# A vision-transformer tower on one core: the shifted image's two loads on two queues, one patch copy on ScalarE, small vectors in another order

## What was changed

ScalarE issues only the first load of the shifted image and GpSimd the second, as its first instruction, each with a semaphore of its own. ScalarE loads its table early and makes the patches of the image that is shifted sideways, which VectorE did. The two loads of gamma go from ScalarE's queue to GpSimd's, ahead of GpSimd's regrouping; the three loads of biases go behind it. On VectorE the copy of the identity and the zeroing of `projw` move behind the patches, and the splitting of the biases moves behind the normalisation of the second pair of groups.

```diff
--- before.py
+++ after.py
@@ -177,7 +177,8 @@
             return w, SMALL[w].index(what)
 
 
-        img_in, up_in, zero_in = sem("img_in"), sem("up_in"), sem("zero_in")
+        img_in, zero_in = sem("img_in"), sem("zero_in")
+        up_in = [sem(f"up_in{b}") for b in range(B)]
         first_in = sem("first_in")
         pad_done = sem("pad_done")
         patches_done = sem("patches_done")
@@ -185,7 +186,7 @@
         tokw_in, qkvw_in, projw_in, rw_in = sem("tokw_in"), sem("qkvw_in"), sem("projw_in"), sem("rw_in")
         projb_in, h_biased = sem("projb_in"), sem("h_biased")
         w1_in, w2_in, b2_in = sem("w1_in"), sem("w2_in"), sem("b2_in")
-        gb_in = sem("gb_in")
+        gb_in = [sem("gamma_in"), sem("beta_in")]
         consts = sem("consts")
         idents = sem("idents")
         ones_set = sem("ones_set")
@@ -239,6 +240,21 @@
             queue.dma_start(tokens[:, t, :],
                             patches[i0:i0 + B * (G // TPB) - 1:B, :, :]).then_inc(tokens_in[t], 16)
 
+        def shifted_in(queue, b):
+
+            rows = x[b, :, SHIFT:IMG - SHIFT, :].rearrange("c (i r) w -> i c (r w)", r=PATCH)
+            queue.dma_start(img_up[B + b:B * G:B, :, :].rearrange("i (c r) w -> i c (r w)", c=C),
+                            rows).then_inc(up_in[b], 16)
+
+        def affine_in(queue, n, vec):
+            planes = vec.rearrange("(q c a) -> c q a", c=F // 16, a=1)
+            with nc.allow_non_contiguous_dma(reason="a small vector"):
+                queue.dma_start(gb_a[:, n:n + 1], planes[0:P // 16]).then_inc(gb_in[n], 16)
+                queue.dma_start(gb_b[0:FB, n:n + 1], planes[P // 16:]).then_inc(gb_in[n], 16)
+
+        def patch_view(k, j0=0):
+            return patches[:, j0:G, FK * k:FK * k + FK].rearrange("p j (r c) -> p j r c", c=PATCH)
+
         def load_chunks(queue, dst, rows, done, blocks=1):
 
             for c, p0, r0, r1 in ((0, 0, 0, P), (1, 0, P, D), (1, DB, P, D)):
@@ -305,6 +321,7 @@
                 pool.wait_ge(pool_step, step[0])
 
 
+            shifted_in(pool, 1)
             link(nc.gpsimd.memset(ident[:], 0.0))
             link(nc.gpsimd.affine_select(out=ident[:], in_=ident[:], compare_op=ALU.not_equal, fill=1.0,
                                          base=0, pattern=[[-1, P]], channel_multiplier=1))
@@ -319,14 +336,15 @@
                 link(nc.gpsimd.memset(first_wins[:, :, e:e + 1], float(NE - e)))
             nc.gpsimd.memset(bias_in[:], 0.0).then_inc(bias_zero, 1)
             pool.wait_ge(bias_zero, 1)
+            affine_in(pool, 0, tok_gamma)
+            pool.wait_ge(patches_done, 4)
+            regroup(pool, 3)
             with nc.allow_non_contiguous_dma(reason="small vectors"):
                 pool.dma_start(bias_in[:, 0:NB1], b_attn.rearrange("(p c) -> p c", c=NB1)).then_inc(bias_loaded, 16)
                 pool.dma_start(bias_in[:, NB1:NB1 + NB2],
                                b1.rearrange("e n -> (e n)").rearrange("(p c) -> p c", c=NB2)).then_inc(bias_loaded, 16)
                 pool.dma_start(bias_in[0:NE, NB1 + NB2:], router_b.rearrange("(p c) -> p c", c=1))\
                     .then_inc(bias_loaded, 16)
-            pool.wait_ge(patches_done, 4)
-            regroup(pool, 3)
             nc.gpsimd.memset(max_parts[:].bitcast(fp32), 0.0).then_inc(consts, 1)
             link(nc.gpsimd.memset(expert_rows[:], 0.0))
             ev = expert_rows[:].rearrange("e (f n) -> e f n", f=NE)
@@ -392,24 +410,18 @@
 
         @block.scalar
         def _(act):
-            def affine_in(n, vec):
-                planes = vec.rearrange("(q c a) -> c q a", c=F // 16, a=1)
-                with nc.allow_non_contiguous_dma(reason="a small vector"):
-                    act.dma_start(gb_a[:, n:n + 1], planes[0:P // 16]).then_inc(gb_in, 16)
-                    act.dma_start(gb_b[0:FB, n:n + 1], planes[P // 16:]).then_inc(gb_in, 16)
-
-            for b in range(B):
-
-                rows = x[b, :, SHIFT:IMG - SHIFT, :].rearrange("c (i r) w -> i c (r w)", r=PATCH)
-                act.dma_start(img_up[B + b:B * G:B, :, :].rearrange("i (c r) w -> i c (r w)", c=C),
-                              rows).then_inc(up_in, 16)
-            affine_in(0, tok_gamma)
+            shifted_in(act, 0)
+            act.wait_ge(warm_set, 1)
+            nc.scalar.activation(first_act[:], warm[:, 0:1], ACT.Identity)
+            act.wait_ge(img_in, 16 * B)
+            nc.scalar.activation(
+                patch_view(2, 1),
+                img[:, :, SHIFT:IMG - SHIFT].rearrange("p r (j c) -> p j r c", c=PATCH), ACT.Copy)\
+                .then_inc(patches_done, 1)
             act.wait_ge(patches_done, 4)
             regroup(act, 1)
-            affine_in(1, tok_beta)
-
-            act.wait_ge(warm_set, 1)
-            nc.scalar.activation(first_act[:], warm[:, 0:1], ACT.Identity)
+            affine_in(act, 1, tok_beta)
+
             zeros = warm[:, 0:NH // 2].unsqueeze(1).to_broadcast([P, 2, NH // 2])
             nc.scalar.activation(w1_lo[0:DB, 1, :].rearrange("p (a n) -> p a n", a=2), zeros[0:DB],
                                  ACT.Copy).then_inc(rows_zero, 1)
@@ -501,7 +513,8 @@
             def qkvw_high(c):
                 nc.scalar.activation(qkvw_hi[:, c, :], qkvw[:, c, :], ACT.Copy).then_inc(qkvw_hi_done, 1)
 
-            act.wait_ge(gb_in, 16 * 4)
+            for n in range(2):
+                act.wait_ge(gb_in[n], 16 * 2)
             act.wait_ge(ones_set, 2)
             for stage, n in ORDER:
                 if stage == "tok_t":
@@ -571,26 +584,21 @@
             nc.vector.memset(first_up[:, :, 0:SHIFT, :], 0.0).then_inc(zero_in, 1)
             nc.vector.memset(patches[:, 0, 2 * FK:3 * FK], 0.0).then_inc(pad_done, 1)
             nc.vector.memset(ft_b[:], 1.0).then_inc(ones_set, 1)
-            dve.wait_ge(idents, 1)
-            nc.vector.tensor_copy(ident_r[:], ident[:]).then_inc(idents, 1)
-            nc.vector.memset(projw[:], 0.0).then_inc(proj_zero, 1)
-
-            def patch_view(k, j0=0):
-                return patches[:, j0:G, FK * k:FK * k + FK].rearrange("p j (r c) -> p j r c", c=PATCH)
-
             dve.wait_ge(img_in, 16 * B)
             nc.vector.tensor_copy(patch_view(0), img[:].rearrange("p r (j c) -> p j r c", c=PATCH))\
                 .then_inc(patches_done, 1)
-            nc.vector.tensor_copy(
-                patch_view(2, 1),
-                img[:, :, SHIFT:IMG - SHIFT].rearrange("p r (j c) -> p j r c", c=PATCH)).then_inc(patches_done, 1)
             dve.wait_ge(pad_done, 1)
             nc.vector.tensor_copy(patch_view(2)[:, 0, :, SHIFT:PATCH], img[:, :, 0:SHIFT]).then_inc(patches_done, 1)
-            dve.wait_ge(up_in, 16 * B)
+            for b in range(B):
+                dve.wait_ge(up_in[b], 16)
             dve.wait_ge(first_in, 16)
             dve.wait_ge(zero_in, 1)
             nc.vector.tensor_copy(patch_view(1), img_up[:].rearrange("p r (j c) -> p j r c", c=PATCH))\
                 .then_inc(patches_done, 1)
+
+            dve.wait_ge(idents, 1)
+            nc.vector.tensor_copy(ident_r[:], ident[:]).then_inc(idents, 1)
+            nc.vector.memset(projw[:], 0.0).then_inc(proj_zero, 1)
 
             n_rstd = [0]
             stats_of = [0]
@@ -722,16 +730,12 @@
             nc.vector.memset(v_aug[:, :, 0:2 * H + 1:2, :], 0.0).then_inc(ones_set, 1)
             nc.vector.memset(qkvw_lo[0:DB, 1, :].bitcast(fp32), 0.0).then_inc(rows_zero, 1)
             nc.vector.memset(rw_lo[0:DB, 1, :].bitcast(fp32), 0.0).then_inc(rows_zero, 1)
-            dve.wait_ge(bias_loaded, 16 * 3)
-            nc.vector.tensor_copy(bias_parts[:, 0, :], bias_in[:]).then_inc(bias_hi, 1)
-            dve.wait_ge(bias_hi, 1)
-            nc.vector.tensor_tensor(bias_parts[:, 1, :], bias_in[:], bias_parts[:, 0, :].bitcast(fp32),
-                                    ALU.subtract).then_inc(bias_split, 1)
             nc.vector.memset(xt[0:DB, 3, :].bitcast(fp32), 1.0).then_inc(ones_set, 1)
 
             def tok_turned(t):
 
-                dve.wait_ge(gb_in, 16 * 4)
+                for n in range(2):
+                    dve.wait_ge(gb_in[n], 16 * 2)
                 dve.wait_ge(ones_set, 1)
                 dve.wait_ge(ftb_full, t + 1)
                 nc.vector.tensor_scalar(ft_b[0:FB, cols(t)], big[1][0:FB, 512 * (t % 2):512 * (t % 2) + P],
@@ -766,6 +770,11 @@
                     tok_turned(n)
                 if (stage, n) == ("tok_t", 1):
                     normalise(token_rows, 1, F)
+                    dve.wait_ge(bias_loaded, 16 * 3)
+                    nc.vector.tensor_copy(bias_parts[:, 0, :], bias_in[:]).then_inc(bias_hi, 1)
+                    dve.wait_ge(bias_hi, 1)
+                    nc.vector.tensor_tensor(bias_parts[:, 1, :], bias_in[:], bias_parts[:, 0, :].bitcast(fp32),
+                                            ALU.subtract).then_inc(bias_split, 1)
                 if stage == "norm":
                     normalise(h_rows, n, D)
                 if stage == "x2_t":
```

## What the kernel has to compute

```python
xp = jnp.pad(x, ((0, 0), (0, 0), (s, s), (s, s)))          # s = 2, p = 4
x_up = xp[..., :-2 * s, s:-s]
x_left = xp[..., s:-s, :-2 * s]
out = jnp.concatenate([x, x_up, x_left], axis=1)
out = ...                                                  # (B, 256 tokens, 144 features)
out = (out - mu) * jax.lax.rsqrt(var + 1e-05) * ln_gamma + ln_beta
h = out @ W + b
...
h = h + attention(layernorm(h))      # q, k, v = x @ W_attn + b_attn, causal softmax, @ W_proj + b_proj
h = h + experts(layernorm(h))        # argmax of router, gelu(x @ w1 + b1) @ w2 + b2, plus x
```

## Baseline

| | before |
|---|---|
| time of the runs | 90.98 and 93.31 us, median 92.14 |
| the profiled execution | 91.07 us |
| its span | 89.1 us |
| TensorE busy | 79.5 us (89%) |
| VectorE busy | 57.8 us (65%) |
| ScalarE busy | 42.6 us (48%) |
| GpSimd busy | 24.1 us (27%) |
| granted TensorE clock | 1.0 |

### Profiler output for the unedited kernel

The page is one execution under the profiler, slowest core; times in us unless marked ns, Lnnn a source line. Parts: engine busy times, 40 slices in busy tenths (PEclk is TensorE's granted clock), DMA queues, the critical chain, the costliest instruction groups (busy, mean ns, idle before and its releaser), DMA issues.

```text
span 89.1 us, 2003 instructions
## 1 busy us (share of the span) xinstructions
PE 79.5 (89%) x763; PEld 61.2 (69%) x763; DVE 57.8 (65%) x154; ACT 42.6 (48%) x79; POOL 24.1 (27%) x49
## 2 busy tenths in 40 slices
PE   4999969958988959999979999989889999999990
PEld 1334337318975937778858787568686899989970
DVE  5699588675999976357946888568985632551010
ACT  0003947086979265796486565656730162105200
POOL 5699530443034000500014513345500052000000
PEclk9999999999999999999999999999999999999999
DMA  0324889492000000000000000000000000110011
GB/s 0 84 56 104 239 233 182 79 314 48 11 7 0 0 0 0 4 0 7 0 0 7 0 0 0 7 0 0 7 0 0 0 0 0 44 44 7 0 44 44
DMA packets 5370, 3.51 MB, mean 39 GB/s; under 512 B 1545, under 2 KB 5086, under 8 KB 5362
## 3 DMA queue, kind: packets, MB, share of 16 engines
q1 hardware_dynamic: 4626, 3.15, 13.9%
q10 hardware_dynamic: 592, 0.17, 0.8%
q0 software_dynamic: 144, 0.08, 0.5%
HBM read 2.68 MB, written 0.39 MB: 34 GB/s over the span
## 4 chain that ended last, share of the span: by engine, by line
PE 62%; DVE 22%; issue 5%; ACT 3%; DMA 3%; SPq 1%; POOL 1%; DVEq 0%
PE small L844 29%; PE big L844 26%; DMA img<-in_x_dram 3%; PE big L895 2%; PE small L937 2%; DVE xt L630 2%; DVE xt L628 2%; ACT probs L490 2%; DVE xn L638 1%; DVE qk_t L654 1%; DVE neg_max L667 1%; DVE bias_parts L726 1%; DVE recip L680 1%; DVE stats L743 1%; ACT qk_t L480 1%
## 5 line engine op out<-in xcount | busy, mean ns | idle before, releaser
L844 PE MATMUL big<-warm 128*128 128x512 bf16 x53 | 14.1, 425 | 1.3 <-DVE warm L568 1.3
L350 POOL TENSOR_SCALAR_AFFINE_SELECT probs<-probs 128x512 f32<-128x512 f32 x12 | 7.3, 636 | 23.8 <-ACT probs L490 23.8
L844 PEld LDWEIGHTS big<-qk_t 64*128 64x128 f32 x96 | 9.4, 185 | 3.4 <-issue 2.7
L844 PE MATMUL big<-qk_t 64*128 64x128 f32 (+1 forms) x96 | 11.0, 306 | 0.7 <-ACT probs L490 0.5
L490 ACT ACTIVATE probs<-big 128x1536 f32<-128x1536 f32 x6 | 8.7, 1452 | 5.9 <-PE big L844 5.8
L844 PEld LDWEIGHTS big<-warm 128*128 128x128 bf16 x53 | 5.6, 108 | 8.2 <-issue 2.7
L342 POOL TENSOR_TENSOR rstd<-var_eps,minus_half 128x2 f32<-128x2 f32 x6 | 4.7, 776 | 18.0 <-DVE var_eps L606 18.0
L480 ACT ACTIVATE qk_t<-small 2x512 fp32r<-2x512 f32 x12 | 7.0, 586 | 3.8 <-PE small L937 3.6
L497 ACT ACTIVATE hidden<-big 128x512 f32<-128x512 f32 x6 | 3.4, 596 | 11.1 <-PE big L844 11.1
L844 PE MATMUL small<-w_sb,hidden 128*128 128x192 f32 x48 | 8.5, 328 | 0.0
L844 PEld LDWEIGHTS small<-w_sb,hidden 128*128 128x128 f32 x48 | 7.7, 190 | 0.0
(11 more groups left out here) (134 smaller groups left out, 157.7 us busy)
## 6 DMA issues: line engine op xcount, KB each, us to landing
w_sb<-in_L_ffn_w_dram SPq DMA_DIRECT2D x1, 576.0 KB, 4.5
w_sb<-in_L_ffn_w_dram SPq DMA_DIRECT2D x1, 384.0 KB, 4.9
w_sb<-in_L_ffn_w_dram SPq DMA_DIRECT2D x2, 192.0 KB, 5.5
out_dram<-result SPq DMA_DIRECT2D x4, 96.0 KB, 1.6
qkvw<-in_L_attn_W_attn_dram SPq DMA_DIRECT2D x1, 288.0 KB, 3.2
qkvw<-in_L_attn_W_attn_dram SPq DMA_DIRECT2D x2, 144.0 KB, 4.1
projw<-in_L_attn_W_proj_dram SPq DMA_DIRECT2D x8, 36.0 KB, 3.1
tokens<-patches SPq DMA_DIRECT2D x2, 72.0 KB
```

The costliest lines, as they stand in the source:

```text
L350: nc.gpsimd.affine_select(out=blk, in_=blk, compare_op=ALU.is_ge, fill=0.0, base=0, pattern=[[0, HG], [1, P]], channel_multiplier=-1)\
L844: return nc.tensor.matmul(o, l, r, start=start, stop=stop, **k)
```

## A guess before measuring

The prediction took the start as bound by a chain from pixels through statistics and rstd on GpSimd to normalisation, with TensorE nearly saturated behind it. It summed 91.07 + 0.7 + 0.1 to near 91.9 us, range 90.5 to 93.3.

## Measured

Run time went up by 2.4%.

| | before | after |
|---|---|---|
| median of the runs | 91.55 us (90.97 to 93.45, 10 runs) | 94.48 us (93.14 to 94.77, 11 runs) |
| ratio after to before | | 1.0242, 95% interval 1.017 to 1.0314 |
| the profiled execution | 91.07 us | 93.45 us |
| its span | 89.1 us | 91.3 us |
| GpSimd busy | 24.1 us | 26.3 us |

The change makes the kernel about 2.4% slower; the interval leaves open whether it is by more than 2%.

The account below looks back on a forecast made before the run.

Parts of the forecast that it names:

- the delay of the first rstd through GpSimd's queue: First rstd on GpSimd: free at about 10.85 us, not 9.35, 0.7 us after rstd began before; adds 0.7 us.
- VectorE's copy of 0.54 us goes away and the variance comes about half a microsecond earlier, but the gain ends as a wait for GpSimd: VectorE before the statistics: copy and bias split leave, variance about half a microsecond earlier, gain ending as a wait.
- GpSimd works in order, and three more issues make it end 1.5 us later: GpSimd ahead of rstd: three added issues at 0.55 us, about 1.65 us, less some 0.15 of a closing gap.
- the price of a first issue: GpSimd's queue: its first issue holds it 0.99 us, later ones 0.55; the first cost merely changes its owner.
- the gap that closed: GpSimd's queue ahead of rstd: a gap closes, taking some 0.15 us off the added issues.
- The split of the biases, put later, costs 0.1 us, and their rows land in time: VectorE behind the second normalisation: next statistics perhaps 0.1 us later; bias rows leave at about 15 us, no wait.
- A delay of the first rstd passes to the end almost whole: From first rstd to the end: TensorE nearly saturated behind it, so a delay or gain should pass almost whole.
- The slower end that the prediction priced: GpSimd's three added issues cost 0.99 us each and bias rows miss the product: about 93.6 us; slower beyond 2%, chance 0.18.

## Afterwards

### Why the prediction was wrong

The forecast was 91.9 us, no change beyond 2%, in a range up to 93.3 us. The kernel got slower by 2.4% (1.7 to 3.1%), with a median of 94.48 us; at full clock it took 93.14 to 93.45 us, at the very end of that range and about 2.1 us above the kernel before, where the forecast had added 0.8 us. The step that failed is the delay of the first rstd through GpSimd's queue: it was put at 0.7 us and measured 1.82 us.

The main cause, as far as the runs show it, for about 1.3 of those 2.1 us: moving the second load of the shifted image to the head of GpSimd's queue. With that load alone put back on ScalarE the kernel took 91.82 to 91.97 us at full clock instead of 93.14 to 93.45, and the ratio to the kernel before fell from 1.0242 to 1.0072. With GpSimd's queue wholly as before, and gamma issued by SyncE, it stayed at 1.0068; that remainder is not GpSimd's, which there waited 1.61 us for the variance, while VectorE had waited for ScalarE's regrouping to land at 9.8 us. Why that landing is late is open. What gamma's two issues cost by themselves was not settled.

- *VectorE's copy of 0.54 us goes away and the variance comes about half a microsecond earlier, but the gain ends as a wait for GpSimd.* Right. The variance came 0.65 us earlier, at 9.41 us, and VectorE then waited 3.32 us for the first rstd.
- *GpSimd works in order, and three more issues make it end 1.5 us later.* The mechanism was right; this is the term that was mis-sized. GpSimd's last constant ended about 2.6 us later, so that the first rstd began at 11.97 us, 1.82 us later than before and not 0.7.
- Where the 2.6 us came from. The constants began at 2.22 us instead of 0.80, which is 1.42 us for the image load: 0.83 us of issue, and 0.61 us before it began, while the memset that used to stand first began at 0.80. The forecast had 0.99 us for it, the price of a first issue. Then the constants themselves, from the first to the zeroing of `bias_in`, took 3.46 us instead of 2.77, since they now ran beside VectorE's copies of the patches: the memset of 128x16 took 0.43 us instead of 0.11 and the four of `first_wins` 1.24 instead of 0.58. The forecast had nothing for this 0.69 us. The remaining 0.5 us is gamma's two issues, 1.18 us together, less the 0.41 us by which the first bias load got shorter and the gap that closed; the forecast had 0.5 us too (two issues of 0.55 us, less 0.44 for the first bias load and 0.15 for the gap). So of the 1.14 us by which the forecast was short, 0.43 lie in the image load and 0.69 in the constants.
- That the slow memsets are a collision is borne out by the run with the image load put back: there the same memsets, ahead of the copies again, took 0.11 and 0.58 us. In the kernel after, the memset of 128x16 ended at 4.65 us and the first of `first_wins` at 5.20, each 0.05 us after a copy of VectorE had ended (4.60 and 5.15). The Trainium skill, SBUF — State Buffer, "SBUF: two separate sides", says that VectorE, in an instruction of a 2-port perf mode (an fp32 copy within SBUF goes into one), and GpSimd share a pair of ports as an exclusive lock and that the one that comes second blocks for the whole of the other's instruction. The trace agrees, with GpSimd's memsets at about two to four times their length and these ends; it doesn't show the mode of the copies.
- *The split of the biases, put later, costs 0.1 us, and their rows land in time.* The rows did land in time, though they left at 16.60 us and not at about 15, as the last bias load had landed only at 16.18. The profiled execution shows 0.5 us of waiting for it, and the q, k, v product came 2.14 us later where rstd had moved by 1.82, so the split cost some 0.3 us there; but with the split moved out of the way the kernel took 93.22 to 93.29 us at full clock, the same as with it. In the total it costs nothing that these runs can tell apart.
- *A delay of the first rstd passes to the end almost whole.* Right for the delay: 1.82 us there, 2.2 us in the span. It does not hold for taking it back. With GpSimd's last three constants moved behind the rstds the first one came at 9.48 us, 2.5 us earlier, and the kernel took 92.56 and 92.88 us at full clock: less than 0.7 us came back. The tokens that GpSimd itself regroups landed at 12.1 us, since their DMA too was issued late, and TensorE's 36 products of zeros ran to about 12 us. A late queue delays all that stands in it, and clearing one consumer only uncovers the next.

The slower end that the prediction priced, each added issue at 0.99 us and 93.6 us in all, came near the time, but in part by luck. Its three issues make 93.2 us, and the rest was for bias rows that come too late, which they did not. The cost that was missing sat on one issue and on the constants behind it, not spread over three.

### What to carry to other kernels

A DMA issued by a compute engine is work in that engine's order: price it by when everything behind it now starts, and look what those later instructions will run beside. Before moving an issue to a queue that looks idle, find the first instruction of that queue that sits on the path, and compare its slack (here 0.80 us) with the whole shift, the time before the first issue included. When a chain of waits ends on a long DMA, read the idle time of the engine that waited for it, here 0.51 us of 7.34, and test it by moving the waiter before believing it.

### What the runs showed of the hardware

- The first DMA issue of GpSimd began 0.61 us after the point at which a memset in the same place began (1.41 against 0.80 us) and took 0.83 us; the later ones took 0.53 to 0.67 us each. Some that ran beside VectorE's copies of the patches took 0.73 to 0.99 us, but others beside the same copies took 0.55 and 0.56, so what makes an issue long is open.
- GpSimd's issue rows say nothing of the landing: rows of about 0.57 us for the router biases went with landings after 7.3, 4.0 and 2.0 us. The Trainium skill, Perfetto Trace Analysis, "Summary: the profiler window per engine type", says that the window of such an instruction ends with the generation of descriptors and leaves out the movement of data; the trace agrees.
- A small load beside the loads of the large weights landed late. With gamma put back on ScalarE ahead of it, the last 16 elements of beta, issued at 9.12 us, landed 4.5 us later in one run, and issued at 7.65 us, 7.2 us later in another.
- The 36 products of zeros did not take a fixed time: 9.97 us before, 10.70 after, 9.41 to 10.79 over the profiles, all at a granted clock of 1.00. In the profile before, the weight loads between them follow each other every 0.43 us up to 5.46 us and then every 0.21; after, the change comes at 6.78. Such a filler is itself a floor for the work behind it: with the first rstd at 9.48 us, the normalised tokens, begun at 10.24, were taken only at 11.89.
